# Attention over a masked graph with residual and layer norm: the order of the last two row tiles changed (weight ring, exponentials, block turns, transposes)

## What was changed

All of it acts after the last scores, on tiles 29 to 31. The ring of four begins at block 3 of tile 30, and its places are taken in the order keys, keys, own, own; the first two copies of the ring wait only for the last scores. The four exponentials of tile 31 come after the copies of slots 1, 2, 3 and 4 (they came in slots 0, 1, 3 and 7). The two turns are in slots 1 and 3 (1 and 2 before). The result of tile 29 and the own part of tile 30 go from the end of tile 31's last score slot to slot 2 of the next round. The DMA queue takes the first piece back before it writes the second. TensorE's transposes for tile 31 stand one slot earlier.

```diff
-LAST_EXPS = (0, 1, 3, 7)
-LAST_TURNS = (1, 2)
+LAST_EXPS = (1, 2, 3, 4)
+LAST_TURNS = {1: 0, 3: 1}
-RING, RING_FROM, RING_SHIFT = 4, 2, 80
+RING_PLACES, RING_FROM, RING_SHIFT = (2, 3, 1, 0), 3, 80
+RING = len(RING_PLACES)
+LAST_RESULT = 2
@@ ring_place
-    return ((2 * i + par - (TILES - 2)) * BLOCKS + g - RING_FROM) % RING
+    return RING_PLACES[((2 * i + par - (TILES - 2)) * BLOCKS + g - RING_FROM) % RING]
@@ DMA queue, tile()
-                if exists(fi):
-                    if isinstance(i, int) and t == 2:
-                        sp.wait_ge(prep_dve, PREP_DVE)
-                    at_least(sp, res_ready, t - 2)
-                    sp.dma_start(fin_in[:, 0, :], m_tiles[t - 2]).then_inc(fin_m_loaded, 16)
-                next_adj(i, par, 0)
+                def load_fin_m():
+                    (the same lines)
                 if turns and is_last(pi, ppar):
-                    for n in range(turns):
-                        put_out(pi, ppar, n)
-                    for n in range(turns):
-                        if n == turns - 1:
-                            load_fin_x()
-                        take_back(pi, ppar, n)
+                    put_out(pi, ppar, 0)
+                    take_back(pi, ppar, 0)
+                    load_fin_m()
+                    put_out(pi, ppar, 1)
+                    load_fin_x()
+                    take_back(pi, ppar, 1)
                 else:
+                    load_fin_m()
+                    next_adj(i, par, 0)
@@ TensorE, slot()
-                by_pe = exists(ti) and by_tensor_engine(ti, tpar, g)
+                ahead = behind(i, par, j, SPLIT_LAG - 1)
+                if exists(ahead[0]) and is_last(*ahead[:2]):
+                    ti, tpar, g = ahead
+                    by_pe = by_tensor_engine(ti, tpar, g)
+                else:
+                    by_pe = exists(ti) and not is_last(ti, tpar) and by_tensor_engine(ti, tpar, g)
@@ ScalarE, weights_hi()
-                first_round = BLOCKS * (TILES - 2) + RING_FROM + 2
-                if in_tail(i, par, g) and first_round <= u < first_round + 2:
+                if in_tail(i, par, g) and u < BLOCKS * (TILES - 2) + RING_FROM + 2:
                     act.wait_ge(s_ready, BLOCKS * TILES)
-                elif in_tail(i, par, g) and u >= first_round + 2:
+                elif in_tail(i, par, g):
                     act.wait_ge(pv_done, u + 1 - RING)
@@ VectorE, slot()
                 if last and j in LAST_TURNS:
-                    turn_squares(pi, ppar, LAST_TURNS.index(j))
+                    turn_squares(pi, ppar, LAST_TURNS[j])
+                if last and not ending and j == LAST_RESULT:
+                    reconstruct(ni, npar)
+                    own_part(ai, apar)
@@
-                if j == 7:
+                if j == 7 and not (exists(i) and is_last(i, par)):
                     if exists(ai):
                         reconstruct(ai, apar)
```

More of the change, by code:

```diff
@@ L400, in load_fin_x @@
                         sp.dma_start(fin_in[:, 1, :], x_tiles[t - 2]).then_inc(fin_x_loaded, 16)
-                if exists(fi):
-                    if isinstance(i, int) and t == 2:
-                        sp.wait_ge(prep_dve, PREP_DVE)
-                    at_least(sp, res_ready, t - 2)
-                    sp.dma_start(fin_in[:, 0, :], m_tiles[t - 2]).then_inc(fin_m_loaded, 16)
-                next_adj(i, par, 0)
-                if turns and is_last(pi, ppar):
-                    for n in range(turns):
-                        put_out(pi, ppar, n)
-                    for n in range(turns):
-                        if n == turns - 1:
-                            load_fin_x()
-                        take_back(pi, ppar, n)
-                else:
+                def load_fin_m():
+                    if exists(fi):
+                        if isinstance(i, int) and t == 2:
+                            sp.wait_ge(prep_dve, PREP_DVE)
+                        at_least(sp, res_ready, t - 2)
+                        sp.dma_start(fin_in[:, 0, :], m_tiles[t - 2]).then_inc(fin_m_loaded, 16)
+                if turns and is_last(pi, ppar):
+                    put_out(pi, ppar, 0)
[4 more added lines that the diff above has]
+                    take_back(pi, ppar, 1)
+                else:
+                    load_fin_m()
+                    next_adj(i, par, 0)
                     for n in range(turns):
```

## The program it belongs to

```python
x_bar = jnp.mean(x, axis=0, keepdims=True)
lQ = masked_x @ Wlq;  lK = x @ Wlk;  lV = x @ Wlv + blv
gQ = masked_x @ Wgq;  gK = x_bar @ Wgk;  gV = x_bar @ Wgv + bgv
es = masked_x @ Wes;  eV = masked_x @ Wev + bev
local_scores = jnp.where(adj_matrix, lQ @ lK.T * scale, -1e9)
global_scores = gQ @ gK.T * scale
max_score = max(row max of local_scores, global_scores, es)
le, ge, ee = exp(local_scores - max_score), exp(global_scores - max_score), exp(es - max_score)
denom = jnp.sum(le, axis=-1, keepdims=True) + ge + ee
res = le / denom @ lV + ge / denom * gV + ee / denom * eV
out = layernorm(x + jnp.maximum(res, masked_x))
```

## Where the time went without the edit

| | before |
|---|---|
| time, median of 3 (lowest to highest) | 806.62 us (805.9 to 806.71) |
| the profiled execution: time, span | 806.58 us, 804.8 us |
| busy in the span: TensorE products | 795.5 us (99%) |
| VectorE | 644.4 us (80%) |
| ScalarE | 339.0 us (42%) |
| GpSimd | 251.9 us (31%) |
| chain that ended last, by engine | TensorE 96%, VectorE 2%, DMA 1%, ScalarE 1%, issue 1% |
| granted TensorE clock over the span | 0.999 |
| mean of one: exponential of 128 x 1024 (L754) | 1138 ns |
| mean of one: high part (L771), low part (L979) | 631 ns, 685 ns |
| mean of one: turn of 128 x 1024 (L971) | 1241 ns |

### One profiled run, no edit

The page is one execution under the profiler, slowest core; times in us unless marked ns, Lnnn a source line. Parts: engine busy times, 40 slices in busy tenths (PEclk is TensorE's granted clock), DMA queues, the critical chain, the costliest instruction groups (busy, mean ns, idle before and its releaser), DMA issues.

```text
span 804.8 us, 16991 instructions
## 1 busy us (share of the span) xinstructions
PE 795.5 (99%) x5214; PEld 719.5 (89%) x5214; DVE 644.4 (80%) x1383; ACT 339.0 (42%) x595; POOL 251.9 (31%) x295
## 2 busy tenths in 40 slices
PE   8999999999999999999999999999999999999997
PEld 7897899999999999999999999999999999999987
DVE  4777878888888878888887878888887878888875
ACT  3542544344444433344444433444444433444442
POOL 0004133333332333333232333333323333333331
PEclk9999999999999999999999999999999999999999
DMA  7212688787878898787878798787888888787853
GB/s 228 83 48 53 216 226 252 230 244 228 220 212 244 206 251 249 224 240 211 238 207 244 207 254 249 220 241 207 232 224 221 236 248 244 224 228 219 247 171 92
DMA packets 153685, 171.37 MB, mean 213 GB/s; under 512 B 46912, under 2 KB 129472, under 8 KB 153664
## 3 DMA queue, kind: packets, MB, share of 16 engines
q1 hardware_dynamic: 153664, 171.11, 75.9%
HBM read 101.32 MB, written 69.73 MB: 213 GB/s over the span
## 4 chain that ended last, share of the span: by engine, by line
PE 96%; DVE 2%; DMA 1%; ACT 1%; issue 1%; SPq 0%; POOLq 0%; DVEq 0%; POOL 0%; ACTq 0%
PE ps L524 31%; PE ps L525 31%; PE ps L526 31%; DMA raw_wlk<-in_L_gnn_Wlk_dram 1%; PE ps L546 1%; PE ps L640 0%; DVE v_sum L849 0%; DVE kt_lo L863 0%; DVE turned L971 0%; ACT val L717 0%; DVE val L857 0%; PE ps L583 0%; PE ps L613 0%; DVE xs_lo L842 0%; ACT xs_hi L712 0%
## 5 line engine op out<-in xcount | busy, mean ns | idle before, releaser
L464 POOL TENSOR_SCALAR score<-adj_in 128x1024 f32<-128x1024 uint8 x128 | 134.9, 1054 | 507.4 <-DVE pt_lo L979 400.6
L771 ACT ACTIVATE pt_hi<-score 128x512 fp32r<-128x512 f32 x248 | 156.3, 631 | 318.3 <-PE ps L526 315.0
L524 PE MATMUL ps<-val,pt_hi 128*128 128x256 f32 x1000 | 278.0, 278 | 0.2
L525 PE MATMUL ps<-val,pt_hi 128*128 128x256 f32 x1000 | 276.4, 276 | 0.0
L526 PE MATMUL ps<-val,pt_lo 128*128 128x256 f32 x1000 | 276.4, 276 | 0.0
L940 DVE CUSTOM_DVE_ANT_0 score<-ps,score 128x512 f32<-128x512 f32 x256 | 173.9, 680 | 86.8 <-PE ps L526 84.2
L525 PE MATMUL ps<-kt_lo,mt_hi 128*128 128x512 f32 x512 | 202.5, 395 | 0.0
L526 PE MATMUL ps<-kt_hi,mt_lo 128*128 128x512 f32 x512 | 202.5, 395 | 0.0
L524 PE MATMUL ps<-kt_hi,mt_hi 128*128 128x512 f32 x512 | 201.7, 394 | 0.0
L525 PEld LDWEIGHTS ps<-val,pt_hi 128*128 128x128 f32 x1000 | 187.9, 188 | 11.4
L524 PEld LDWEIGHTS ps<-val,pt_hi 128*128 128x128 f32 x1000 | 187.8, 188 | 11.2 <-DVE pt_lo L979 0.8
(11 more groups left out here) (110 smaller groups left out, 614.2 us busy)
## 6 DMA issues: line engine op xcount, KB each, us to landing
spare<-turned SPq DMA_DIRECT2D x125, 512.0 KB, 4.2
score<-spare SPq DMA_DIRECT2D x500, 128.0 KB, 3.8
adj_in<-in_adj_dram SPq DMA_DIRECT2D x64, 256.0 KB, 3.5
x_in<-in_x_dram SPq DMA_DIRECT2D x8, 512.0 KB, 4.0
m_in<-in_L_gnn_masked_x_dram SPq DMA_DIRECT2D x64, 64.0 KB, 2.8
fin_in<-in_L_gnn_masked_x_dram SPq DMA_DIRECT2D x32, 128.0 KB, 2.2
fin_in<-in_x_dram SPq DMA_DIRECT2D x32, 128.0 KB, 4.7
out_dram<-y SPq DMA_DIRECT2D x32, 128.0 KB, 3.1
```

The source lines that it names most:

```text
L464: gp.tensor_scalar(score[par][:, cols], adj_in[:, cols], -1.0, MASKED, ALU.add, ALU.mult).then_inc(bias_ready, 1)
L524: pe.matmul(o, w_hi, m_hi, start=start, stop=False, skip_group_check=True)
L525: pe.matmul(o, w_hi, m_lo, start=False, stop=False, skip_group_check=True)
L771: act.activation(by_squares(weight_buffers(i, par, g)[0]), transposed(i, par, g, by_tensor_engine(i, par, g)), ACT.Copy).then_inc(pt_hi_re ...
```

## On the chip

About level: a run takes 0.31% less time than it did.

The kernel after takes 803.48 us (median of 14 runs, 802.6 to 806.2). The kernel before, run beside it, takes 805.97 us (median of 14, 805.1 to 808.77). The ratio is 0.9969, with a 95% interval of 0.9957 to 0.9981: faster by 0.31%, or 2.5 us (1.5 to 3.5). In the slowest four of the 14 runs after (805.8 to 806.2 us) TensorE's mean granted clock was 0.996, in the ten others (802.6 to 804.67 us) 0.999 or 1.000.

What follows compares the result with a forecast made beforehand. TensorE was taken to bound the kernel, also in the tail: 2.34 us of stops less 0.3 us left for stops gives a gain of 2.0 us, so 804.6 us, range 803.9 to 805.8.

Steps and rivals of the forecast that it cites:

- The ceiling: TensorE's tail, 777.37 to 799.19 us: of 21.82 us, 19.48 are units and transposes, 2.34 are stops that can go.
- The start of the tail: Tile 30: block 3's copy at about 775.0 us, block 4's right behind, first turn ending near 778.9 instead of 780.68.
- The way through memory: First turn's end to the copy for tile 31's block 2: 7.66 us as before, so the copy comes at 786.5.
- the 0.3 us left for stops at tile 31's blocks 0 to 2: Tile 31's blocks 0, 1 and 2 are tight; 0.3 us of stops stay there, so the gain is 2.0 us.
- the norm of tile 29 between blocks 0 and 1: VectorE has this norm between tile 31's blocks 0 and 1, told among the tight places left 0.3 us for stops.
- the base: Time of the kernel before, 806.62 us, off which the gain of 2.0 us was taken for the forecast of 804.6 us.
- a chain from the early copies, with the transposes ahead besides: Tail: early copies bring low parts of blocks 3 to 7 0.5 to 1.2 us ahead; earlier transposes remove two stops.
- The danger named in the prediction: Copies ahead of the exponentials wait, transposes stop TensorE some 2 us, memory way starts later: 807.4 us; chance of slower 0.05.

## Afterwards

### Why the prediction missed its range although its mechanism held

The main cause of the measured gain is that TensorE's stops between units in the tail are gone. The tail, from the first unit behind the last score product to the start of the last product, went from 24.44 to 22.17 us, 2.27 us; the medians of 14 runs differ by 2.5 us (interval 1.5 to 3.5). Over the eight kernels profiled here, the rest of the span, without this tail and without the head (the stretch up to the first product of the values), differs by no more than 0.25 us.

**The ceiling held.** The prediction worked out that 2.34 us of the tail were stops, from 13 undisturbed units of 1.36 us and four sets of transposes of 0.45, 19.48 us together. In the trace after the same stretch, from the last product of tile 30's block 2 to the last of all, takes 795.36 - 775.80 = 19.56 us, and its only long steps are the four sets. The 2.34 us were not all waits, though: in the trace before the six stops add up to 1.45 us beyond the usual step of 0.115, the slower first product behind each to 0.63, and the remaining 0.26 is a slower pace of the products.

**The start of the tail came as told.** It expected block 3's copy right at the end of the last scores, block 4's behind it, and the first turn's end 1.8 us earlier by the clock of the kernel before. The copies start 0.19 us into the tail instead of 1.58, and the turn ends at 777.14, which is 3.95 us into the tail (5.93 before): 1.98 us earlier. The way through memory, from the first turn's end to the copy of tile 31's block 2, was taken at 7.66 us and took 7.64. That it did hangs on the changed order of the DMA queue, which the prediction did not name: with the second write put ahead of the first take-back again the same way took 10.23 us.

**The step that failed in the sum: the 0.3 us left for stops at tile 31's blocks 0 to 2.** They did not come: of the 0.3 us only 0.08 were left over the undisturbed work. The low parts of blocks 0, 1 and 2 ended 1.11, 0.98 and 0.61 us ahead of their units. The forecast put the norm of tile 29 between blocks 0 and 1 on VectorE. In the trace after only its last instruction, 0.41 us at 783.03, stood there (as before, 0.40 us at 786.43); the rest went ahead of block 0's low part, which began at 781.90, and block 1's low part still ended 0.98 us early.

**The step that failed for the range: the base.** The forecast took its gain off 806.62 us, the median of three runs; over 14 runs the same kernel has 805.97, so 0.65 us of the 1.12 us between forecast and measurement come from there. The tail's gain of 2.27 instead of 2.0 is another 0.27, and 0.20 lies outside the tail and within the interval. The forecast's gain of 2.0 us taken off 805.97 gives 803.97, just inside the range. Nor is 805.97 the last word: in a later series of 29 runs the same kernel had a median of 806.43, so a base taken apart from the changed kernel's own runs is uncertain by some tenths. One source of the spread is seen in the traces: the head, which waits for the first weights and is the same code in all kernels here, differs by more than the change is worth. The first product of the values started at 11.17 us in the profile of before and at 9.74 in that of after; over eight profiles it went from 9.74 to 12.84.

**What the prediction did not see: how much the parts hang together.** It told the gain as a chain from the early copies, with the transposes ahead besides, and gave no price for a part left out. With one part undone at a time, the tail (22.17 us with all) was 23.03 with the old ring, 22.95 with the exponentials a slot earlier, 22.94 with the transposes in their old slots, and 24.24 with the second write ahead of the first take-back. These losses, 0.86 + 0.78 + 0.77 + 2.07, are nearly twice the gain, although 0.16 to 0.33 us of each of the first three is slower pace of the products and no stop. The new ring alone, with all else as before, took the two stops at blocks 3 and 4 away, but the tail was only 0.17 us shorter (24.27): at block 5 the starts were 0.68 us apart, behind a turn and a low part that took 1.14 us instead of 0.69. Even with 0.45 us taken off for that, an estimate, the ring alone gives 0.6 us of the 2.27. A unit freed of one stop meets the next late operand; the stops went only with the ring, the exponentials and the transposes together. The moved turn, results and queue order, all three put back at once, were not needed for that: without them no step had a stop over 0.1 us.

**The danger named in the prediction, a later way through memory, can arise by a route that it had not named.** It feared copies that wait ahead of the exponentials; in the runs the order of the DMA queue brought it. With the second turn moved back a slot, the second write ahead of the take-back costs 2.60 us of the piece's return (0.80 by the later issue, 1.80 by the longer way) and brings back a stop of 2.04 us (2.39 between starts, of which 0.35 are transposes). The change moves both, the turn and the write, and so avoids it. By the Trainium skill, DMA: Bandwidth & Descriptors, section "Issuing engines are not separate DMA queues", DMAs run on the same 16 engines and interleave with each other, whichever engine issues them. The trace agrees so far as a share of 0.90 to 1.06 of the engines was busy from 786 to 789 us while this take-back was under way. In the kernel after, however, it was 0.79 to 1.10 from 781 to 785 us during the shorter take-back, so the share alone does not explain the longer way; which transfer held it up was not measured.

Open: with the turns, results and queue order all as before the tail was 0.42 us longer with no stop over 0.1 us, and that loss is almost all pace, whose cause no run here shows. The time of that kernel (804.07 us, 0.9974 of before, interval 0.9956 to 0.9992) is not apart from that of the change, so it is not shown that these three moves gain anything.

### What to carry to other kernels

When an engine that bounds the end stops at several places in a row, add up the stops for the ceiling, then follow every later buffer of the chain to its new time: removing the first stops alone brings little where the next operand is late too. Where two transfers of one queue depend on different producers, put the one that the bounding engine needs next ahead, above all when the other's producer is moved later. For gains of a few tenths of a percent compare stretches of the traces, head and tail apart, and take the base from many runs beside those of the changed kernel.

### What the runs showed of the hardware that was not expected

**Where TensorE waited longer at the start, its clock fell, and that cost more than the wait.** In two of the eight profiles TensorE idled 1.31 and 1.47 us for the second weight matrix, and 0.78 us again. Then its granted clock was 0.57 in the mean from 9 to 13 us, between the two levels of 1.2 and 2.4 GHz, and 0.50 from 10 to 12 us, which is the lower one; with an idle of 0.83 and again 0.78 us (before), or of 1.23 us once (after), it stayed at 1.00. The rows are TensorE's timeline of the kernel before, then that of the kernel after with the second write put ahead of the first take-back, then the latter's windows (us, busy by engine, PEclk, DMA share, GB/s):

```profile
8.12 0.66 PE L532 MATMUL ps<-ident,raw_wlk 128*128 128x128 f32 x4 [0.83 <-DMA raw_wlk<-in_L_gnn_Wlk_dram]
9.55 1.97 PE L583 MATMUL ps<-wq_t,wk_t 128*128 128x256 f32 x8 [0.78 <-ACT wk_t L727]
```

```profile
8.22 0.66 PE L537 MATMUL ps<-ident,raw_wlk 128*128 128x128 f32 x4 [1.47 <-DMA raw_wlk<-in_L_gnn_Wlk_dram]
9.66 3.53 PE L588 MATMUL ps<-wq_t,wk_t 128*128 128x256 f32 x8 [0.78 <-ACT wk_t L737]
```

```profile
9.00:13.00 4.00, 3.34 (x9) 2.75 (x9) 1.96 (x5) 0.51 (x1) 0.00 (x0) 0.57 1.02 241
```

The same eight products take 3.53 us instead of 1.97, and the head is 12.84 us instead of 11.17. By the Trainium skill, TensorE: Matmul & The Clock Gate, section "Part 1: The HAM clock gate", the array's clock is 1.2 GHz when it has been idle and 2.4 GHz when it has been busy. The trace agrees so far as the granted clock fell to 0.50 behind the two idle stretches; TensorE also worked between them, and no run here shows which of the two stretches brought the fall.

**TensorE's products of one shape come at two paces.** At a granted clock of 1.00 they start about 113 ns apart in some stretches and about 118 in others. From the second product of tile 31's block 3 to the last product of all are 58 steps. They took 795.36 - 788.76 = 6.60 us in the kernel after (114 ns each) and 796.45 - 789.62 = 6.83 us in the one with turns, results and queue order as before (118 ns each), at a granted clock of 1.00 in both stretches. The timelines, after first:

```profile
788.76 0.28 PE L530 MATMUL ps<-val,kt_hi 128*128 128x256 f32 x1
...
795.36 0.28 PE L531 MATMUL ps<-val,kt_lo 128*128 128x256 f32 x1
```

```profile
789.62 0.28 PE L526 MATMUL ps<-val,kt_hi 128*128 128x256 f32 x1
...
796.45 0.28 PE L527 MATMUL ps<-val,kt_lo 128*128 128x256 f32 x1
```

The slower pace often begins at a stop or behind transposes and lasts for one to five units. In a tail of 180 products it is worth up to 0.4 us, and the prediction had no term for it.
